# One scale of 2048 columns on GpSimd, in place of two of 1024, for the rotated queries and keys of a tile

### Which function is being tuned?

```python
q, k, v = jnp.split(x @ Wqkv, 3, -1)          # 16 heads of 64 each
q = l2norm(q) * qs                            # t / max(|t|, 1e-12), per head
k = l2norm(k) * ksc
q = q * cos * scale + rotate_half(q) * sin * scale
k = k * cos * inv + rotate_half(k) * sin * inv
out = local_attention(q, k, v)                # windows of 32, softmax
x = out @ Wo + x
```

### What was edited?

GpSimd's `scale` does nothing when it is called for half 0 of a tile; when called for half 1 it waits for both joins and scales queries and keys in one instruction of 2048 columns, then counts both halves as ready. The very first tile, whose keys VectorE joins and scales in the lead-in, keeps its instruction of 1024 columns. All calls stay where they are in the list of steps.

```diff
                 if k.tile(off) is None:
                     return
-                heads = slice(s * H, (s + 1) * H)
+                first = k.count(off) == 0
+                if s == (1 if first else 0):
+                    return
+                heads = slice(0, H if first else 2 * H)
+                n = H if first else 2 * H
                 pool.wait_ge(S["norm_chain"], (k.count(off) + 1) * TILE_STEPS)
-                pool.wait_ge(S["join_done"], max(2, k.count(off) * 2 + s + 1))
+                pool.wait_ge(S["join_done"], k.count(off) * 2 + 2)
                 g.tensor_tensor(rot[:, off % 2, heads, :], rot[:, off % 2, heads, :],
-                                ny[:, off % 2, heads].unsqueeze(2).to_broadcast([P, H, E]), ALU.mult).then_inc(S["rot_ready"], 1)
+                                ny[:, off % 2, heads].unsqueeze(2).to_broadcast([P, n, E]), ALU.mult).then_inc(S["rot_ready"], 1 if first else 2)
```

### Where does the old version spend its time?

One profiled execution on the slowest core, in us unless ns is written; L12 is line 12 of the kernel. 1 busy time (PEld: TensorE's weight loads), 2 busy tenths in 40 slices (PEclk: granted clock), 3 DMA queues, 4 the chain that ended last, 5 costly groups with the idle time before them and its releaser, 6 DMA issues.

```text
span 1688.2 us, 46234 instructions
## 1 busy us (share of the span) xinstructions
PE 1620.4 (96%) x19054; PEld 953.5 (56%) x19054; DVE 1504.3 (89%) x3026; ACT 1058.3 (63%) x1845; POOL 1151.8 (68%) x542
## 2 busy tenths in 40 slices
PE   5799999999999999999999999999999999999998
PEld 3555555555565565555555555556555555565556
DVE  7899989999799997999979999898988999899973
ACT  4657657566576575765756667658566566575653
POOL 3687666767767866678747686686765876667760
PEclk8999999999999999999999999999999999999999
DMA  4110110201102111011021010111100101101010
GB/s 130 43 26 2 26 38 18 51 15 26 26 2 54 26 40 25 2 26 40 15 51 29 11 26 2 54 26 40 26 17 11 50 2 26 39 2 26 14 39 26
DMA packets 78673, 48.34 MB, mean 29 GB/s; under 512 B 6240, under 2 KB 73984, under 8 KB 78464
## 3 DMA queue, kind: packets, MB, share of 16 engines
q1 hardware_dynamic: 78464, 45.38, 11.1%
HBM read 19.93 MB, written 1.05 MB: 12 GB/s over the span
## 4 chain that ended last, share of the span: by engine, by line
PE 75%; DVE 13%; POOL 5%; issue 4%; ACT 1%; DMA 0%; POOLq 0%; SPq 0%; DVEq 0%
PE banks L520 17%; PE banks L416 16%; PE banks L505 9%; PE banks L439 8%; PE banks L572 7%; PE banks L473 6%; PE banks L489 4%; PE banks L584 4%; POOL rot L1609 2%; DVE sm L1302 2%; DVE negm L1292 2%; DVE ss L1266 2%; PE banks L467 1%; DVE ms L1259 1%; POOL rot L1619 1%
## 5 line engine op out<-in xcount | busy, mean ns | idle before, releaser
L1619 POOL TENSOR_TENSOR rot<-rot,ny 128x1024 f32<-128x1024 f32 x191 | 364.2, 1908 | 320.3 <-DVE ny L1092 313.6
L1609 POOL TENSOR_TENSOR rot<-rot,ms 128x1024 f32<-128x1024 f32 x191 | 451.5, 2366 | 14.4 <-DVE ms L1259 14.4
L416 PE MATMUL banks<-wqk,xsa 128*128 128x512 f32 x768 | 400.5, 613 | 2.9 <-DMA wqk<-in_wqks 1.8
L520 PE MATMUL banks<-yT,mh 128*128 128x512 f32 x736 | 331.9, 593 | 0.0
L886 ACT ACTIVATE yT<-banks 128x512 f32<-128x512 f32 x384 | 215.2, 594 | 145.3 <-PE banks L505 143.6
L841 ACT ACTIVATE sq<-banks 128x512 f32<-128x512 f32 x384 | 226.0, 597 | 116.2 <-PE banks L416 115.2
L1629 POOL TENSOR_TENSOR pn<-sm,rinv 128x1024 f32<-128x1024 f32 x96 | 184.1, 1917 | 129.0 <-DVE rinv L1319 128.8
L1256 DVE TENSOR_TENSOR rot<-banks,tab 128x512 f32<-128x512 f32 x384 | 259.8, 677 | 13.7 <-ACT sq L841 13.3
L1259 DVE TENSOR_TENSOR ms<-banks,tab 128x512 f32<-128x512 f32 x384 | 261.9, 682 | 0.3 <-POOL rot L1609 0.2
L439 PEld LDWEIGHTS banks<-consts,rot 128*128 128x128 f32 x1536 | 179.8, 141 | 125.0 <-issue 80.7
L1266 DVE TENSOR_REDUCE ss<-sq 128x16 f32<-128x1024 f32 x192 | 231.9, 1211 | 17.4 <-ACT sq L841 17.4
(11 more groups left out here) (140 smaller groups left out, 2030.0 us busy)
## 6 DMA issues: line engine op xcount, KB each, us to landing
x_win<-x_tok SPq DMA_DIRECT2D x144, 128.0 KB, 2.5
wqk<-in_wqks SPq DMA_DIRECT2D x24, 256.0 KB, 2.9
wv_s<-in_wvt SPq DMA_DIRECT2D x6, 512.0 KB, 4.3
wo_s<-in_wo SPq DMA_DIRECT2D x6, 512.0 KB, 5.6
x_win<-x_tok SPq DMA_DIRECT2D x48, 64.0 KB, 2.1
x_win<-x_tok SPq DMA_DIRECT2D x48, 48.0 KB, 2.1
w_s<-in_w SPq DMA_DIRECT2D x6, 341.0 KB, 3.0
w_s<-in_w SPq DMA_DIRECT2D x6, 192.0 KB, 3.0
```

Of the source, the lines that this page charges most:

```text
L416: mm(ps[:, (g * 4 + n) % 3, :], xsa[:, c:c + P], wqk[:, n * 512:(n + 1) * 512], start=True, stop=True).then_inc(S["qk_full"], 1)
L520: last = mm(ps[:, 7, :], mh[:, e, p, :], yT[:, e, p, :], start=(n == 0), stop=(n == 2 * PAIRS - 1))
L1609: g.tensor_tensor(rot[:, off % 2, heads, :], rot[:, off % 2, heads, :], ms[:, heads, :], ALU.add).then_inc(S["join_done"], 1)
L1619: g.tensor_tensor(rot[:, off % 2, heads, :], rot[:, off % 2, heads, :], ny[:, off % 2, heads].unsqueeze(2).to_broadcast([P, H, E]), ALU.mu ...
```

### How fast was the old version?

| what | us |
|---|---|
| median of 3 runs | 1683.78 (1683.52 to 1687.07) |
| the profiled execution's own time | 1690.02 |
| its span in the profile | 1688.2 |
| TensorE busy (PE) | 1620.4 (96%) |
| VectorE busy (DVE) | 1504.3 (89%) |
| GpSimd busy (POOL) | 1151.8 (68%) |
| ScalarE busy (ACT) | 1058.3 (63%) |
| line 1619, the scales | 364.2, 191 of 1908 ns each |
| line 1609, the joins | 451.5, 191 of 2366 ns each |

### What happened to the run time?

Slower: a run takes 17.8% more time than it did.

The changed kernel takes 1985.39 us (median of 4 runs, 1982.01 to 1990.12) against 1685.42 us before: a ratio of 1.178, with a 95% interval of 1.174 to 1.181, so some 300 us slower. The forecast was 1806 us, in a range of 1755 to 1845 us: the direction held, the size did not.

What follows compares the result with a forecast made beforehand. The prediction took TensorE, busy 1620.4 us of the 1688.2 us span, as the bound. Waits of 62 us and 80 us made 142 us, less some 20 us for VectorE catching up, for 1806 us, range 1755 to 1845.

Steps and rivals of the forecast that it cites:

- Where it would be lost: TensorE waits for scaled rows at a turn's fifth tile (24 turns) and tile 1 (16 turns): 142 us in all.
- The wait at tile 1: In 16 turns the 4.52 us product precedes the merged scale, which ends about 5 us late: 80 us.
- The wait at tile 4: At a turn's fifth tile the scale, following the second join, ends near 905.5, costing TensorE about 2.6 us: 62 us over 24 turns.
- I take off some 20 us: Deduction from the summed delays, because VectorE, itself 89% busy, catches up during a stall.
- the sum: The two delays on TensorE, 62 us at the fifth tile and 80 us at tile 1, adding up to 142 us.
- A stall priced by its length alone: Each TensorE wait was counted at its own length: about 2.6 us at the fifth tile, about 5 us at tile 1.
- Fewer instructions save nothing by themselves: On GpSimd, merging the scales was to gain nothing in itself, since scales are paid by the column.

### Why was the prediction wrong?

The main cause: the merged scale makes TensorE, which has no slack there, wait mostly 3.4 to 6.9 us for the scaled rows at two places of a turn (one of the 24 rounds of GpSimd's list), and behind nearly every such wait TensorE runs at about half its clock for up to some 6 us. The places are the tile scaled at the start of a turn (`off` 1, here tile 1), in the 16 turns with a piece of the other attention, and the one scaled at its end (`off` 4, here tile 4). TensorE idles 206 us more and needs 94 us more for the same matrix instructions; together that is the 300 us by which the profiled span grew. With those two tiles scaled at the old places in two instructions, the kernel took 1748.9 us and not 1985.4.

- **Where it would be lost: right for most of it.** The prediction named tile 4, in all turns, and tile 1, in the 16 turns with the other attention. Scaling tile 1 as before gave 110 us back, tile 4 a further 126 us. The last 62 us, at tiles 2 and 3, it left out.
- **The wait at tile 1: right in mechanism, slightly small.** GpSimd's product of probabilities and values (4.5 us) now comes ahead of the scale. Forecast 16 waits of about 5 us, 80 us; measured 5.6 to 6.9 us, 95.8 us. Calling the merged scale ahead of that product took them down to 1.4 to 2.6 us, and the kernel to 1888.9 us.
- **The wait at tile 4: mis-sized.** Forecast 2.6 us in 24 turns, 62 us in all; measured mostly 3.4 to 3.6 us in 23 turns, 80.0 us in all. The prediction let the scale start at the end of the second join. In the trace it starts 1.3 us later, because the norms are not ready until 0.14 us before: the earlier join now runs beside VectorE's steps that form them, and one step takes 2.30 us in place of 0.19. The Trainium skill, "SBUF — State Buffer", section "Who interferes with whom", has this exclusion between VectorE instructions with two SBUF inputs and GpSimd instructions that read SBUF, and the trace agrees, with the step ending 0.05 us behind the join. To keep GpSimd out of the norms is no remedy: with the joins and that product held back until the norms were done the kernel took 2055.4 us, since the join then starts later still.
- **"I take off some 20 us" because VectorE catches up: this step failed.** Nothing was given back: where TensorE waits for VectorE (mainly at two lines, 572 and 556), it waited 36.8 us and not 11.4. Instead, tiles 2 and 3, which the sum left out, cost 62 us: that is how far the kernel with only those two merged lies above the one before.
- **A stall priced by its length alone: the step that failed most.** TensorE's clock behind a stall was not in the sum. After a wait of 3.62 us the granted clock was 0.52 for 5.6 us, after 5.72 us 0.56 for 6.8 us; the same two places before the change ran at 1.00. With dummy multiplications in these waits and the rows as late as ever, the mean clock was 0.989, the real work took 84 us less of TensorE, and the kernel took 1923.2 us, although the filling itself was some 20 us too long. So most of the 94 us by which TensorE's busy time rose is the slow clock behind idling. The Trainium skill, "TensorE: Matmul & The Clock Gate", section "What's actually happening", says that the array's clock is gated by how busy it has been of late; these runs agree.
- **"Fewer instructions save nothing by themselves": right.** GpSimd was busy 12 us less, on an engine with time to spare. Merging costs, rather, because the first half reports only with the second: back in two instructions, but at the late place, the kernel took 1853.2 us, so 132 us are due to the merging and the other 168 us to the place.

The balance in the profiles: of the 178 us between the 122 us forecast and the 300 us measured, 94 are TensorE's longer busy time, 31 the larger waits at tiles 1 and 4 (175.8 us, of which 3.1 stood there before, against 142), 33 other waits, and 20 the amount taken off. Of the other waits, 25 are those for VectorE at lines 572 and 556.

### What carries over to other kernels?

Before two instructions that feed an in-order engine are merged, ask when the first consumer starts: a merged producer reports its first half only with the second, and behind everything that is now in front of it. Price a new wait on TensorE by its length and by the slow stretch behind it: here a wait of 3.6 us cost about 2.7 us more (5.58 us at 0.52), one of 1.8 us nothing more, and at lengths between these it varied. And a stall at one place hides those behind it, so costs of parts, undone one at a time, do not simply add up.

### What did the runs show of the hardware that was not expected?

- In the kernel after, all 16 waits at tile 1 in the turns with the other attention and nearly all of those of about 3.4 us or more at tile 4 were followed by a group of eight transpositions at 246 ns each, against 136 ns in such a group behind waits of 2.1 us or less. The length of the wait alone did not decide it: with the merged scale of tile 1 ahead of the product, the clock was 0.50 for the next 2 us behind a wait of 2.17 us, and 1.00 behind one of 3.40 us.
- VectorE instructions of 32 columns with two SBUF inputs grew from 0.19 to 2.30 and 4.47 us beside a join and a product on GpSimd; with GpSimd kept out of those steps VectorE's busy time was back at 1505.3 us. Such growth looks like work on the page and is only waiting: of the changed kernels, the one with the least of it was the slowest.
- Of the 171 us, 114 are in two lines of that kind (1083 and 1091), and 55 in lines 1346 and 1081, which combine one SBUF tensor with scalars. In the rows below, such an instruction, of 0.17 us elsewhere, starts 0.04 us behind a join and ends 0.04 us behind its end:

```profile
770.29 2.35 POOL L1609 TENSOR_TENSOR rot<-rot,ms 128x1024 f32<-128x1024 f32 x1 [3.69 <-DVE ms L1259]
...
770.33 2.35 DVE L1081 TENSOR_SCALAR nt<-ss 128x32 int32<-128x32 int32 x1
```

- One scale of 2048 columns took 3.62 us, two of 1024 columns twice 1.90 us: merging saves about 0.2 us per tile on GpSimd.
